# A routed expert stage on one core: all whole-array products of a pair's turn in a row, then row halves, then column halves, and the y copy ahead of the next pair's activations

### Which function is being tuned?

```python
x_norm = layernorm(x)                                   # 2048 tokens x 256
probs = softmax(x_norm @ gate_w.T)                      # 64 experts
topk_w, topk_idx = top_k(probs, 6)                      # and normalised: combine
h = silu(einsum('th,eih->tei', x_norm, experts_w1))     # inner width 176
y = einsum('tei,ehi->teh', h, experts_w2)
routed_out = einsum('teh,te->th', y, combine)
g = silu(routed_out + shared_out)
out = x + attention(x_norm) * g
```

### What was edited?

In TensorE's order a turn becomes: main part of `up` of the next pair, transposes of the pair after it, main part of `down` of this pair, its rest on row halves, and last the rest of `up` on column halves. For this the PSUM banks of `up` and the transposed rows get a second set of buffers. VectorE copies y ahead of the next pair's hidden values, SyncE waits for the two releases in their new order, and four of GpSimd's early gathers of y move ahead of the wait for the last even pair's store. The shared products and the first attention products at the end of the stage move to other banks and places.

```diff
+        up_bank = [bank[2:4], bank[6:8]]
...
                 def two(j, more):
+                    load_w2(2 * j + 2, 0, n0 + 2 * j + 1)
                     load_w1(2 * j + 3, 1, n0 + 2 * j + 2)
-                    load_w2(2 * j + 2, 0, n0 + 2 * j + 1)
                     store_y(2 * j, 0, n0 + 2 * j + 1)
+                    load_w2(2 * j + 3, 1, n0 + 2 * j + 2)
                     if more:
                         load_w1(2 * j + 4, 0, n0 + 2 * j + 3)
-                    load_w2(2 * j + 3, 1, n0 + 2 * j + 2)
                     store_y(2 * j + 1, 1, n0 + 2 * j + 2)
...
             gather_ks(0, range(0, 2), yg_first, E // 2 - 2)
 
+            for c in range(2):
+                for i in range(2):
+                    pool.wait_ge(xg_t_done[c][i], E // 4)
+            pool.sem_inc(gathers_begun, 1)
+            gather_ks(1, range(0, 2), yg_first, E // 2 - 2)
+
             pool.wait_ge(y_stored[0], 16 * (E // 4))
             pool.sem_inc(gathers_begun, 1)
             gather_ks(0, range(2, 4), yg_first, E // 2 - 1)
 
             for i in range(2):
-                for c in range(2):
-                    pool.wait_ge(xg_t_done[c][i], E // 4)
                 pool.wait_ge(hid_ready[i], E // 2)
-            pool.sem_inc(gathers_begun, 1)
-            gather_ks(1, range(0, 2), yg_first, E // 2 - 2)
-
             pool.wait_ge(y_stored[1], 16 * (E // 4))
...
                 def two(j):
-                    hidden_tanh(n0 + 2 * j)
-                    copy_x(1, n0 + 2 * j + 1, m0 + j)
-                    hidden_tanh(n0 + 2 * j + 1)
                     copy_x(0, n0 + 2 * j + 2, m0 + j + 1)
+                    hidden_tanh(1, n0 + 2 * j + 1)
+                    copy_x(1, n0 + 2 * j + 3, m0 + j + 1)
+                    hidden_tanh(0, n0 + 2 * j + 2)
...
                         for v in finishing[u:u + 1]:
                             finish(r, v, 0)
+                        y_evac(u, n0 + 2 * t + u, m0 + t)
                         if not (isinstance(t, int) and t == NT - 1 and u == 1):
                             hidden(1 - u, n0 + 2 * t + u + 1)
-                        y_evac(u, n0 + 2 * t + u, m0 + t)
...
             def experts(r):
                 n0, m0, last = r * (E // 2), r * (E // 4), E // 4 - 1
+                end = E // 2
+
+                def step(c, n, m):
+
+                    up_main(1 - c, n + 1, m + c)
+                    transpose_x(c, n + 2, m + 1)
+                    down_main(c, n, m)
+                    down_rest(c)
+                    up_rest(1 - c)
+
+                def two(j):
+                    step(0, n0 + 2 * j, m0 + j)
+                    step(1, n0 + 2 * j + 1, m0 + j)
...
-                def two(j):
-                    n, m = n0 + 2 * j, m0 + j
-                    up(1, n + 1, m)
-                    transpose_x(0, n + 2, m + 1)
-                    down(0, n, m)
-                    up(0, n + 2, m + 1)
-                    transpose_x(1, n + 3, m + 1)
-                    down(1, n + 1, m)
-
                 if isinstance(r, int):
                     repeat(pe, r, last - 1, two)
-                    up(1, E // 2 - 3, last - 1)
-                    transpose_x(0, E // 2 - 2, last)
-                    down(0, E // 2 - 4, last - 1)
-                    transpose_z(0, bank[6])
-                    down(1, E // 2 - 3, last - 1)
-                    up(0, E // 2 - 2, last)
-                    transpose_x(1, E // 2 - 1, last)
-                    g_of(0, bank[7])
-                    up(1, E // 2 - 1, last)
-                    down(0, E // 2 - 2, last)
-                    vo_of(0, bank[6])
-                    down(1, E // 2 - 1, last)
+                    transpose_z(0, bank[0])
+                    up_main(1, end - 3, last - 1)
+                    pe.wait_ge(zt_ready, 1)
+                    transpose_x(0, end - 2, last)
+                    down_main(0, end - 4, last - 1)
+                    down_rest(0)
+                    up_rest(1)
+                    pe.wait_ge(xg_t_ready[0], end - 1)
+                    g_of(0, bank[0])
+                    down_main(1, end - 3, last - 1)
+                    down_rest(1)
+                    up_main(0, end - 2, last)
+                    pe.wait_ge(gt_ready, 1)
+                    transpose_x(1, end - 1, last)
+                    up_rest(0)
+                    up_main(1, end - 1, last)
+                    down_main(0, end - 2, last)
+                    down_rest(0)
+                    up_rest(1)
+                    vo_of(0, bank[1])
...
+                down_main(1, n0 + end - 1, m0 + last)
+                down_rest(1)
```

More of the change, by code:

```diff
@@ L190, in gated_moe_attention @@
         th = [room(0, 2 * SLOTS) for _ in range(2)]
-        xg_t = [room(0, HC * SLOTS).rearrange("p (c s) -> p c s", c=HC) for _ in range(2)]
+        xg_t = [[room(0, HC * SLOTS).rearrange("p (c s) -> p c s", c=HC) for _ in range(2)]]
         hid = [[room(0, 2 * SLOTS) for _ in range(2)]]
@@ L207, in gated_moe_attention @@
         vo = sb("vo", [2, H])
+        xg_t.append([space_b[:, used[1] + i * HC * SLOTS:used[1] + (i + 1) * HC * SLOTS].rearrange("p (c s) -> p c s", c=HC)
+                     for i in range(2)])
         scores = room(1, 3 * P)
@@ L638, in copy_x, with hidden_tanh @@
                     act.wait_ge(xg_t_done[c][i], m + 1)
-                    act.wait_ge(up_done[i], n)
-                    act.copy(xg_t[i][:].rearrange("p c s -> p (c s)"), bank[i][:]).then_inc(xg_t_ready[i], 1)
-            def hidden_tanh(n):
+                    if not isinstance(n, int) or n > 1:
+                        act.wait_ge(up_done[i], n - 1)
+                    act.copy(xg_t[c][i][:].rearrange("p c s -> p (c s)"), bank[i][:]).then_inc(xg_t_ready[i], 1)
+            def hidden_tanh(c, n):
                 for i in range(2):
@@ L645, in hidden_tanh @@
                     act.wait_ge(hid_ready[i], n)
-                    act.activation(th[i][:], bank[2 + i][:], ACT.Tanh, scale=0.5).then_inc(th_ready[i], 1)
+                    act.activation(th[i][:], up_bank[c][i][:], ACT.Tanh, scale=0.5).then_inc(th_ready[i], 1)
             def experts(r):
@@ L651, in two @@
                 def two(j):
-                    hidden_tanh(n0 + 2 * j)
-                    copy_x(1, n0 + 2 * j + 1, m0 + j)
-                    hidden_tanh(n0 + 2 * j + 1)
                     copy_x(0, n0 + 2 * j + 2, m0 + j + 1)
+                    hidden_tanh(1, n0 + 2 * j + 1)
+                    copy_x(1, n0 + 2 * j + 3, m0 + j + 1)
+                    hidden_tanh(0, n0 + 2 * j + 2)
                 copy_x(0, n0, m0)
-                repeat(act, r, E // 4 - 1, two)
+                hidden_tanh(0, n0)
+                copy_x(1, n0 + 1, m0)
                 if isinstance(r, int):
+                    repeat(act, r, E // 4 - 2, two)
                     act.wait_ge(gb_in, 16)
@@ L662, in experts @@
                     z_of(0)
-                    z_evac(0, bank[6])
-                    z_of(1)
[L665 to L671, removed]
+                    z_evac(0, bank[0])
+                    copy_x(0, E // 2 - 2, E // 4 - 1)
+                    hidden_tanh(1, E // 2 - 3)
+                    g_evac(0, bank[0])
+                    copy_x(1, E // 2 - 1, E // 4 - 1)
+                    hidden_tanh(0, E // 2 - 2)
+                    hidden_tanh(1, E // 2 - 1)
+                    vo_evac(0, bank[1])
+                    z_of(1)
+                else:
+                    repeat(act, r, E // 4 - 1, two)
+                    hidden_tanh(1, n0 + E // 2 - 1)
             def again(r):
@@ L845, in hidden @@
                         dve.wait_ge(y_done[i], n - 1)
-                    dve.scalar_tensor_tensor(out=hid[c][i][:], in0=th[i][:], scalar=1.0, in1=bank[2 + i][:],
+                    dve.scalar_tensor_tensor(out=hid[c][i][:], in0=th[i][:], scalar=1.0, in1=up_bank[c][i][:],
                                              op0=ALU.add, op1=ALU.mult).then_inc(hid_ready[i], 1)
@@ L912, in experts @@
                     dve.wait_ge(down_done, 2)
-                    dve.tensor_scalar(extra[:, NT - 2:NT, :].rearrange("p s d -> p (s d)"), bank[6][:], 0.5, None, ALU.mult).then_inc(down_read, 1)
+                    dve.tensor_scalar(extra[:, NT - 2:NT, :].rearrange("p s d -> p (s d)"), bank[5][:], 0.5, None, ALU.mult).then_inc(down_read, 1)
                 def four(t, finishing=()):
@@ L942, in experts @@
                         four(t)
+                    y_evac(0, E // 2 - 4, E // 4 - 2)
                     hidden(1, E // 2 - 3)
-                    y_evac(0, E // 2 - 4, E // 4 - 2)
                     y_evac(1, E // 2 - 3, E // 4 - 2)
@@ L1237, in g_of @@
                 pe.wait_ge(gt_ready, b)
+                if b == 1:
+                    pe.wait_ge(vo_ready, 1)
                 for m in range(HC):
@@ L1261, in transpose_x, with up_main @@
                     ins.then_inc(xg_t_done[c][i], 1)
-            def up(c, n, m):
+            def up_main(c, n, m):
```

(60 more changed lines are left out.)

### Where does the old version spend its time?

How to read it: one execution, slowest core, us unless ns; L and a number is a source line. 1 busy time by engine, 2 the same in 40 slices (tenths; PEclk the granted TensorE clock), 3 DMA queues, 4 the chain that set the end, 5 groups by cost and what they waited for, 6 DMA issues and landing times.

```text
span 427.8 us, 7663 instructions
## 1 busy us (share of the span) xinstructions
PE 378.0 (88%) x2129; PEld 290.8 (68%) x2129; DVE 282.6 (66%) x926; ACT 152.9 (36%) x309; POOL 243.3 (57%) x281
## 2 busy tenths in 40 slices
PE   0997867999999999999999999998789999999920
PEld 0896645677677776777777676775568788888810
DVE  4689992368778887884544543433446878877875
ACT  2658652323133231323323232441152533543220
POOL 4442406775555656556565567313777777777771
PEclk9997999999999999999999999999598999999995
DMA  7652002488888887888878778843534334434442
GB/s 269 231 168 66 2 1 76 136 241 282 262 270 247 269 270 254 273 244 280 260 252 273 254 236 255 270 168 102 153 108 123 113 110 123 124 108 117 121 123 62
DMA packets 44666, 78.02 MB, mean 182 GB/s; under 512 B 6784, under 2 KB 33120, under 8 KB 44640
## 3 DMA queue, kind: packets, MB, share of 16 engines
q1 hardware_dynamic: 33184, 47.23, 34.1%
q0 software_dynamic: 10752, 29.37, 23.4%
q10 hardware_dynamic: 704, 1.12, 0.8%
HBM read 56.72 MB, written 20.97 MB: 182 GB/s over the span
## 4 chain that ended last, share of the span: by engine, by line
PE 51%; POOL 24%; issue 13%; DVE 5%; DMA 5%; ACT 0%; POOLq 0%; DVEq 0%; SPq 0%
POOL space_a L505 14%; PE bank L1270 13%; PE bank L1285 12%; PE bank L1290 7%; POOL space_b L505 7%; PE bank L1259 7%; PE bank L1273 7%; PE bank L1157 2%; DMA space_a<-xn_rows,slot_token 2%; POOL space_a L451 1%; PE bank L1148 1%; PE bank L1166 1%; DMA x_all<-in_x_rows 1%; DVE space_b L798 1%; DMA y_rows<-space_a 1%
## 5 line engine op out<-in xcount | busy, mean ns | idle before, releaser
L451 POOL DMA_INDIRECT space_a<-xn_rows,slot_token x128 | 121.4, 948 | 94.9 <-issue 47.7
L646 ACT ACTIVATE space_a<-bank 128x512 f32<-128x512 f32 x64 | 34.7, 595 | 145.0 <-PE bank L1273 145.0
L505 POOL DMA_INDIRECT space_a<-y_rows,y_row x60 | 61.4, 1023 | 18.3 <-issue 18.3
L853 DVE COPY space_a<-bank 128x512 f32<-128x512 f32 x64 | 41.3, 686 | 44.4 <-PE bank L1290 44.4
L846 DVE SCALAR_TENSOR_TENSOR space_a<-space_a,bank 128x512 f32<-128x512 f32 x64 | 41.1, 683 | 34.8 <-ACT space_a L646 34.8
L1270 PE MATMUL bank<-space_a,w_sb 128*128 128x256 f32 x256 | 63.6, 391 | 0.0
L1285 PE MATMUL bank<-w_sb,space_a 128*128 128x256 f32 x256 | 60.7, 380 | 0.3 <-DVE space_a L853 0.3
L1270 PEld LDWEIGHTS bank<-space_a,w_sb 128*128 128x128 f32 x256 | 46.1, 189 | 14.8 <-issue 9.6
L505 POOL DMA_INDIRECT space_b<-y_rows,y_row x36 | 35.6, 988 | 31.0 <-DMA y_rows<-space_a 20.6
L1285 PEld LDWEIGHTS bank<-w_sb,space_a 128*128 128x128 f32 x256 | 46.2, 190 | 5.9 <-issue 0.9
L1178 PE MATMUL bank<-xn_t,up_sb 128*128 128x256 f32 (+1 forms) x192 | 46.9, 396 | 2.6 <-DVE hs L757 2.6
(11 more groups left out here) (145 smaller groups left out, 518.1 us busy)
## 6 DMA issues: line engine op xcount, KB each, us to landing
y_rows<-space_a SPq DMA_DIRECT2D x32, 512.0 KB, 4.2
w_sb<-in_w_t SPq DMA_DIRECT2D x32, 352.0 KB, 4.4
w_sb<-in_w_main SPq DMA_DIRECT2D x32, 256.0 KB
w2r_sb<-in_w_rest SPq DMA_DIRECT2D x64, 48.0 KB
x_all<-in_x_rows SPq DMA_DIRECT2D x4, 512.0 KB, 8.8
xn_rows<-xn_all SPq DMA_DIRECT2D x4, 512.0 KB, 3.1
space_a<-xn_rows,slot_token POOLq DMA_INDIRECT x128, 3.5
out_rows<-space_b SPq DMA_DIRECT2D x16, 128.0 KB, 2.5
```

The costliest lines, as they stand in the source:

```text
L451: pool.indirect_dma_start(xg[c][i][:, h, :], None, xn_rows, bass.IndirectOffsetOnAxis(ap=index(h), axis=0)).then_inc(xg_in[c][i], 16)
L505: pool.indirect_dma_start(ring[b % RING][:, s, k, :], None, y_rows[0:pairs * 2 * SLOTS, :], bass.IndirectOffsetOnAxis(ap=y_row[:, 2 * b + ...
L646: act.activation(th[i][:], bank[2 + i][:], ACT.Tanh, scale=0.5).then_inc(th_ready[i], 1)
L853: dve.tensor_copy(y_sb[c][:, :, i, :], bank[4 + i][:].rearrange("p (s d) -> p s d", s=2)).then_inc(y_ready[i], 1)
```

### How long did it take before?

| what | value |
|---|---|
| median of three runs (lowest, highest) | 430.49 us (429.2, 430.64) |
| the profiled execution: its own time, its span | 429.5 us, 427.8 us |
| granted TensorE clock, mean over the span | 0.962 |
| PE busy | 378.0 us (88%) |
| POOL busy | 243.3 us (57%) |
| DVE busy | 282.6 us (66%) |
| L853, copy of y, one | 686 ns |
| L846, hidden values, one | 683 ns |
| from 120 to 140 us: PE busy, DMA share | 20.00 of 20.00 us, 0.84 |

### What was expected?

The expert stage was taken as bound by TensorE, with GpSimd's back-to-back gathers running to the end. 430.5 us less 5.0 (31 shorter pairs) less 4.4 (four early gathers) gave 421.1 us, range 417.5 to 426.5.

### Did it help?

Change in run time: +0.56%.

| | before | after |
|---|---|---|
| median, all runs | 429.54 us (428.55 to 431.0, 14 runs) | 431.96 us (429.14 to 436.11, 14 runs) |
| ratio to before | | 1.0056, 95% interval 1.0035 to 1.0077 |
| profiled execution: its time, its span | 429.5, 427.8 us | 432.93, 431.2 us |
| PE busy | 378.0 us (88%) | 372.4 us (86%) |
| first weights, 352 KB, issue to landing, median | 4.4 us | 5.6 us |

The change makes the kernel slower by about half a per cent, where 9.4 us less had been forecast.

What follows compares the result with a forecast made beforehand.

Steps and rivals of the forecast that it cites:

- The transposes lose their change of shape: TensorE's transposes in a pair's turn: with half the columns, eight should take 0.86 us instead of 1.02.
- the direct step from row halves to column halves: TensorE's turn: expected to cost what the step from the whole array did, so a pair takes about 6.57 us.
- 31 pairs save 5.0 us: Expert stage on TensorE: turns of about 6.57 us instead of 6.73 save 5.0 us over 31 pairs.
- Issue at about 0.5 us and 4.4 us to land leave 1.7 us: First weights' reload: buffer released at turn's end, needed 6.57 us later, so 1.7 us of margin remain.
- the way to slower: Crowded transfers all land in 6.6 us: 7.1 us a pair, about 436 us; slower by over 0.5%, chance 0.05.
- The hidden values are still ready some 0.8 us before TensorE asks: VectorE: activations now follow two y copies of 0.65 us, yet hidden values are ready some 0.8 us early.
- The sum: Whole kernel: 430.5 us less 5.0 on TensorE's turns and 4.4 on GpSimd's gathers gives 421.1 us.
- Four gathers move into GpSimd's idle time: 4.4 us: GpSimd, idle 6.38 us until 298.22 us: four gathers (5.0 us) move there; a slightly later last store leaves 4.4.
- GpSimd's term: GpSimd issues gathers back to back to the end; four moved into its earlier idle time save 4.4 us.

### Why was the prediction wrong: both gains exist, and three waits that the new order makes cost more than they bring?

**Outcome and main cause.** 421.1 us was forecast, 431.96 measured, 1.0056 of before. The change does save its 0.15 us in a clean turn of TensorE and its 4 to 5 us on GpSimd; it also makes TensorE wait where it hardly waited before. The largest loss is a stall of 4.0 us at the transposes of pair 28 and the half clock behind it: with GpSimd's 4 us of small work (the reciprocal deviations of a second normalisation) moved four experts back, so that the gathers for that pair were no longer held up, the kernel took 426.02 us, 5.9 us less. The second is the wait for the first weights, 4.3 us over the loop: with their load queued ahead of the second weights it took 426.74 us (ratio 0.9956 against 1.0056). The third is a wait of 2.1 us for z, which ScalarE makes only after the last tanh of the loop: with z ahead of it the wait is gone, 2.2 us in the trace. All three mended gave 420.01 us, ratio 0.9779 (0.9752 to 0.9806).

**"The transposes lose their change of shape: 0.86 us instead of 1.02; the direct step from row halves to column halves costs the same; 6.57 us a pair."** Right: 0.87, 1.00 and 6.58 us in the trace of the kernel after. The Trainium skill, "TensorEngine Tiling (Array Packing)", Key Properties, says that a change of tiling mode drains the engine. The traces fit it, as a change has a price in them: the two groups that are seen with and without a change ahead of them take 0.15 us more with it (the transposes) and 0.19 us more (eight main products).

**"31 pairs save 5.0 us."** This is the step that failed. A saving in a turn is one of the loop only if everything that the turn needs arrives in the shorter turn too. 25 turns took 169.06 us instead of 168.56; with the first weights queued first they took 164.79, 3.8 us less than before, which is the 0.15 us of each turn. So the saving was sized rightly for a turn without waits, and the step from there to the loop was wrong.

**"Issue at about 0.5 us and 4.4 us to land leave 1.7 us."** This, the forecast's margin for the reload of the first weights, is where that step broke. Both numbers are those of the old order. The load went out 0.9 us after the release, behind three other issues, and landed in 5.7 us, as second weights, first weights and y store now leave together at the turn's end. 0.9 + 5.7 = 6.6 us, just the length of a turn. The prediction did name this as the way to slower, but as an unlikely one and at 7.1 us a turn; measured were 6.76 us on average. 15 of the 25 turns took at least 0.06 us more than the clean 6.59, and in eight of them the trace names the load of the first weights as the wait, 3.0 us in all. Queued first, the load landed in 3.5 us. "DMA: Bandwidth & Descriptors", Queues, rings and completion order, in the Trainium skill, has each engine take descriptors in ring order, and that fits the shorter landing. Why the y store, the last of the four in both orders, landed in 3.9 instead of 6.3 us too is not settled; it left 2.7 us behind the start of the main products instead of 1.5.

**"The hidden values are still ready some 0.8 us before TensorE asks."** Right: VectorE ends them at 163.09 us, and the products that read them start at 163.92.

**Not in the prediction at all: the stall.** The sum put this at nothing, though the kernel before had already lost 0.74 us there. GpSimd puts four operations of about 4 us, 2.94 of them one power operation, between the gathers of experts 55 and 56. They need a mean and variance from VectorE. In the kernel before these came when the buffers of pair 28's rows came free (246.66 and about 246.5 us); in the kernel after the buffers were free at about 245.4, but with the y copy first, VectorE takes the statistics behind the hidden values, and GpSimd could start only at 247.08. So GpSimd did not gain with TensorE. After the change TensorE asks for the last of pair 28's rows 0.8 us earlier, GpSimd issues its gather 0.4 us later, and from that issue to the transposes it takes 5.8 instead of 3.7 us: 0.8 + 0.4 + 2.1 = 3.3 us more wait (4.03 less 0.74). Why the rows took 2.1 us longer to come is not shown. By the end of the stall the clock had fallen: the next four transposes took 1.11 us instead of 0.66, and at a granted clock of 0.52, that is 1.2 GHz, eight products took 3.38 us instead of 1.73 in the chain that ended last. A forecast from the steady loop alone could not show this; the one irregular turn in the trace of before could have.

**Nor: z.** z is the normalised input of the attention stage. The new order places the transposes of z at the start of a turn, right behind the column halves, where ScalarE has just the tanh to do and z only after it. The old order asked for z in the middle of a turn and did not wait.

**"Four gathers move into GpSimd's idle time: 4.4 us."** Right. Before, GpSimd had 92 gathers left 0.8 us after TensorE's last expert product; now it had them 3.5 us ahead of it, which makes 4.3 us. Made alone in the kernel before, the same move gave a ratio of 0.989 (0.9833 to 0.9946), which is 4.7 us; by the medians (429.34 to 425.13 us, timed side by side) it is 4.2.

**Why 12 us late on TensorE made it only 2.4 us slower.** The last expert product ended at 304.2 us where the forecast had it near 292.4. GpSimd's term still came off, so the kernel ended near the time of before: two gains of about 9.4 us in all against three losses of 4.3 + 5.9 + 2.2 = 12.4 us, of which the kernel before had lost 0.7 to 0.95 already.

### What carries over to other kernels?

When a reorder shortens a loop's turn, list for each buffer when it is released, when its transfer can be issued behind the others in the same queue, and when it is asked for, all in the new order, and take a landing with some us of margin: landings measured in the old order don't carry over. Queue first what is needed first, not what is released first. Look as well at every irregular turn, where another engine does side work; a wait there of 0.74 us that costs little today is the first to grow, and it may take the clock down with it.

### What did the runs show that was not expected?

- The order of two loads in one queue, and with it the point of the turn at which each transfer leaves, changed the landings of all: first weights 5.7 to 3.5 us, y store 6.3 to 3.9, gathers 4.2 to 3.8 (medians from 100 to 240 us), with the same bytes and at a faster turn.
- The granted clock had fallen by the end of the stall of 4.03 us and was 0.52 from 263.9 to 267.4 us; in the kernel before, behind 0.74 us of idle time at the same place, the eight products took their usual 1.89 us.
- The same wait of 2.14 us for z had no such follow-up in the kernel after (the eight products behind it took 1.89 us), but with the first weights queued first they took 3.12 us and with GpSimd's work moved 3.01 us, at a granted clock of 0.56 and 0.58. So the wait for z cost 2.2 us in one kernel and 3.7 to 3.9 in the others, and the losses are not independent: what one repair brings hangs on whether another wait still stands.
- In the times the three repairs add up to within the noise all the same: their ratios against that of the kernel after make 1.0056 - 0.0100 - 0.0137 - 0.0051 = 0.977, and 0.9779 was measured.
